# Top-2 experts of layers 0 and 1 as sorted tiles of chosen pairs, interleaved with attention units

## The diff under test

In layers 0 and 1 the 32 expert slots after the units are gone. For each chunk of 512 tokens the router's two choices are ranked on chip (a matmul with a triangular matrix and about a dozen small VectorE operations), GpSimd scatters each token's row twice to a table in HBM ordered by expert (8 indirect transfers of 128 rows), and SyncE loads it back in four groups. 15 tiles of 128 rows, each of one expert read from a register, then stand between attention units: one 128x512 gate-and-up matmul in plain f32, tanh on ScalarE, two products on VectorE, two transposes, two down matmuls, a store to HBM. GpSimd gathers two rows for each token (8 indirect transfers) and VectorE combines them. The tiles of chunk 0 follow units 91 to 105 of the layer; those of chunk 1 follow units of the next layer (157 to 171, counted from the layer's first, 128 to a layer). All weights of a layer's experts are resident. Positions of side work move accordingly. Layers 2 and 3 keep the dense form.

```diff
+LAG_TURN, LAG_BACK = 2, 4
+SPARSE = (0, 1)
+TILES_MAX = 2 * CT + NE - 1
+ROWS_MAX = (TILES_MAX + 1) * P
+W_ALL = 2 * FF + 2 * DM
...
+SPARSE_POSITIONS = {
+    ("wo", 3, 0): 71, ("norm", 1, 0): 73, ("tr", 1, 0): 75, ("rt", 0): 77, ("rk", 0): 82,
+    ("ht", 0, 0): 89, ("ht", 0, 1): 91, ("ht", 0, 2): 93, ("ht", 0, 3): 97, ("combine", 0): 114,
+    ("wo", 3, 1): 135, ("norm", 1, 1): 136, ("tr", 1, 1): 138, ("rt", 1): 140, ("rk", 1): 145,
+    ("ht", 1, 0): 153, ("ht", 1, 1): 155, ("ht", 1, 2): 157, ("ht", 1, 3): 162, ("combine", 1): 181,
+}
+TILES_AFTER = {0: [91 + i for i in range(TILES_MAX)], 1: [157 + 2 * (i // 2) for i in range(TILES_MAX)]}
...
+                    for of, c in ((l - 1, 1), (l, 0)):
+                        if of in SPARSE:
+                            for i, after in enumerate(TILES_AFTER[c]):
+                                if after == units + (l - of) * len(QUADS) * REP:
+                                    put(("tile", of, c, i))
+                    units += 1
+        if l in SPARSE:
+            continue
...
-        wd = cut(NE, 2 * DM)
-        w_stage = cut(R_STAGE, 2 * FF)
+        w_all = cut(NE * W_ALL)
+        w_of = w_all.rearrange("p (e n) -> p e n", n=W_ALL)
...
+        tile_gate = spare[0][:, 0:512].rearrange("p (a b) -> p a b", a=2)
+        tile_a = spare[0][:, 512:1024].rearrange("p (a b) -> p a b", a=2)
+        tile_at = spare[1][:, 0:512].rearrange("p (a f n) -> p a f n", a=2, f=2)
+        tile_y = spare[1][:, 512:1024].rearrange("p (a b) -> p a b", a=4)
+        back = spare[0][:, :].rearrange("p (a b) -> p a b", b=DM)
...
-            def load_expert(j):
-                sp.dma_start(w_stage[:, j % R_STAGE, :], w_gate_up[j // (NCH * NE) * NE + j % NE])\
-                    .then_inc(s_we[j % R_STAGE], 16)
-
-            def load_down(l):
-                sp.dma_start(wd[:, :, :], w_down[l]).then_inc(s_wd, 16)
+            def load_experts(l):
+                for e in range(NE):
+                    sp.dma_start(w_of[:, e, 0:2 * FF], w_gate_up[l * NE + e]).then_inc(s_we, 16)
+                sp.dma_start(w_of[:, :, 2 * FF:W_ALL], w_down[l]).then_inc(s_we, 16)
+            def load_group(ev):
+                _, l, c, i = ev
+                b, n = block_number(l, c), len(group_tiles(i))
+                if i == 0:
+                    sp.wait_ge(s_scatter, 16 * 2 * CT * (b + 1))
+                    sp.wait_ge(s_tiles_at, b + 1)
+                else:
+                    sp.wait_ge(s_side, SIDE["ht", l, c, i - 1] + 1)
+                sp.dma_start(gathered[:, 0:n * DM].rearrange("p (t d) -> p t d", d=DM),
+                             sent[i * CT * P:(i * CT + n) * P, :].rearrange("(t p) d -> p t d", p=P))\
+                    .then_inc(s_load, 16)
+            def store_tile(i):
+                t = TILES[i][3]
+                sp.wait_ge(s_ev, CHUNK["back", i] + 1)
+                sp.dma_start(made[t * P:(t + 1) * P, :], tile_y[:, i % 4, :]).then_inc(s_store[i % 4], 16)
...
+            def scatter(l, c):
+                b = block_number(l, c)
+                if b == 0:
+                    pool.wait_ge(s_zeros, 16 * (TILES_MAX + 1) // CT)
+                pool.wait_ge(s_rows_of, b + 1)
+                pool.wait_ge(s_load, 16 * CT * b)
+                for t in range(CT):
+                    for choice in range(2):
+                        pool.indirect_dma_start(
+                            sent, bass.IndirectOffsetOnAxis(ap=row_of[:, choice * CT + t:choice * CT + t + 1], axis=0),
+                            hn[:, t, :], None).then_inc(s_scatter, 16)
+            def gather(l, c):
+                b = block_number(l, c)
+                for q in range(4):
+                    pool.wait_ge(s_store[q], 16 * len([i for i, t in enumerate(TILES) if i % 4 == q and (
+                        block_number(*t[1:3]) <= b)]))
+                for choice in range(2):
+                    for t in range(CT):
+                        n = choice * CT + t
+                        pool.indirect_dma_start(
+                            back[:, n, :], None, made, bass.IndirectOffsetOnAxis(ap=row_of[:, n:n + 1], axis=0))\
+                            .then_inc(s_gather, 16)
...
+            def tile_tanh(i):
+                act.wait_ge(s_tg, i + 1)
+                if i >= 2:
+                    act.wait_ge(s_ta, i - 1)
+                act.wait_ge(s_comb, CT * block_number(*TILES[i][1:3]))
+                act.activation(tile_gate[:, i % 2, :], bank(TILE_BANKS[i][0])[:, 0:FF], ACT.Tanh, scale=0.5)\
+                    .then_inc(s_th, 1)
+            def turned_out(i):
+                act.wait_ge(s_t, CHUNK["turn", i] + 1)
+                if i >= 2:
+                    act.wait_ge(s_t, CHUNK["back", i - 2] + 1)
+                act.activation(tile_at[:, i % 2, :, :], ps_t[:, CHUNK["turn", i] % 2, 0:FF].rearrange(
+                    "p (f n) -> p f n", n=P), ACT.Copy).then_inc(s_ev, 1)
+            def back_out(i):
+                act.wait_ge(s_t, CHUNK["back", i] + 1)
+                if i >= 4:
+                    act.wait_ge(s_store[i % 4], 16 * (i // 4))
+                act.activation(tile_y[:, i % 4, :], ps_t[:, CHUNK["back", i] % 2, 0:DM], ACT.Copy, scale=0.5)\
+                    .then_inc(s_ev, 1)
...
+            def rank(ev):
+                _, l, c = ev
+                b, chunk = block_number(l, c), slice(c * CT, (c + 1) * CT)
+                dve.wait_ge(s_side, SIDE[ev] + 1)
+                dve.tensor_copy(ranks, side_bank[:, 0:(CT + 1) * NE].rearrange("p (t e) -> p t e", e=NE))\
+                    .then_inc(s_sf, 1)
+                dve.wait_ge(s_sf, SIDE[ev] + 1)
...
+                dve.tensor_copy(row_of[:, :], slot_of[:, :]).then_inc(s_rows_of, 1)
+                dve.tensor_scalar(expert_at[:, :], begun_sum, -1.0, float(W_ALL), ALU.add, ALU.mult)\
+                    .then_inc(s_tiles_at, 1)
...
+            def tile_product(i):
+                src = bank(TILE_BANKS[i][0])
+                dve.wait_ge(s_th, i + 1)
+                if i >= 2:
+                    dve.wait_ge(s_t, CHUNK["turn", i - 2] + 1)
+                dve.scalar_tensor_tensor(out=tile_a[:, i % 2, :], in0=tile_gate[:, i % 2, :], scalar=1.0,
+                                         in1=src[:, 0:FF], op0=ALU.add, op1=ALU.mult).then_inc(s_tm, 1)
+                dve.wait_ge(s_tm, i + 1)
+                dve.tensor_tensor(tile_a[:, i % 2, :], tile_a[:, i % 2, :], src[:, FF:2 * FF], ALU.mult)\
+                    .then_inc(s_ta, 1)
+            def combine_tiles(l, c):
+                b = block_number(l, c)
+                dve.wait_ge(s_gather, 16 * 2 * CT * (b + 1))
+                for choice in range(2):
+                    if choice:
+                        dve.wait_ge(s_vs, vs[0])
+                    for t in range(CT):
+                        dst = x[:, c * CT + t, :]
+                        ins = dve.scalar_tensor_tensor(out=dst, in0=back[:, choice * CT + t, :],
+                                                       scalar=wtop[:, c * CT + t, choice:choice + 1], in1=dst,
+                                                       op0=ALU.mult, op1=ALU.add)
+                        ins.then_inc(s_comb if choice else s_vs, 1)
+                    vs[0] += 0 if choice else CT
...
+                if kind == "rk":
+                    _, l, c = ev
+                    pe.wait_ge(s_chosen, RANK[ev] + 1)
+                    rows = side_bank[:, 0:(CT + 1) * NE].rearrange("p (t e) -> p t e", e=NE)
+                    pe.matmul(rows, before_b[:, :], chosen[:, :, :], start=True, stop=False)
+                    for t in range(CT):
+                        ins = pe.matmul(rows[:, t + 1:CT + 1, :], one_b[:, 0:1].to_broadcast([P, P]),
+                                        chosen[:, t:t + 1, :].to_broadcast([P, CT - t, NE]), start=False, stop=t == CT - 1)
+                if kind == "ht":
+                    _, l, c, i4 = ev
+                    pe.wait_ge(s_load, 16 * (TOGETHER[ev] + 1))
+                    for n in range(len(group_tiles(i4))):
+                        ins = pe.transpose(side_bank[:, n * P:(n + 1) * P], gathered[:, n * DM:(n + 1) * DM], ident[:, :])
...
+            def tile_gate_up(i):
+                _, l, c, t = TILES[i]
+                b = block_number(l, c)
+                _, before, before_tile = TILE_BANKS[i]
+                if t == 0:
+                    pe.wait_ge(s_tiles_at, b + 1)
+                    pe.load(tile_regs, expert_at[0:1, 0:TILES_MAX])
+                    pe.wait_ge(s_we, 16 * (NE + 1) * (l + 1))
+                pe.wait_ge(s_sf, SIDE["ht", l, c, t // CT] + 1)
+                if before >= 0:
+                    pe.wait_ge(s_e, before + 1)
+                if before_tile >= 0:
+                    pe.wait_ge(s_ta, before_tile + 1)
+                pe.matmul(bank(TILE_BANKS[i][0]), together(c, t // CT)[:, t % CT * P:(t % CT + 1) * P],
```

(186 more changed lines are left out.)

161 lines of the change are left out of this document (110 added, 51 removed), and 37 rows, old and new, of tables (POSITIONS, POSITIONS_FIRST).

## The computation

```python
def _moe(x, wr, wg, wu, wd):                      # wg, wu: (8, 128, 256); wd: (8, 256, 128)
    probs = softmax(x @ wr)
    topv, topi = top_k(probs, 2)
    topv = topv / sum(topv)
    comb = sum(one_hot(topi, 8) * topv[..., None])
    out = 0
    for e in range(8):
        h = silu(x @ wg[e]) * (x @ wu[e])
        out = out + comb[..., e:e + 1] * (h @ wd[e])
    return out

for l in range(4):
    x = clip(x + attention(rms(x, ln1_w[l]), wq[l], wk[l], wv[l], wo[l]), -100, 100)
    x = clip(x + _moe(rms(x, ln2_w[l]), wr[l], wg[l], wu[l], wd[l]), -100, 100)
```

## Baseline

| | |
|---|---|
| median of 3 runs | 1368.24 us |
| profiled execution, its own time | 1370.31 us |
| its span on the slowest core (core 6) | 1368.6 us |
| spans of the 8 cores | 1351.6 to 1368.6 us |
| granted clock of the 8 cores | 0.947 to 0.966 |
| PE busy | 1262.2 us (92%) |
| DVE busy | 949.0 us (69%) |
| ACT busy | 984.9 us (72%) |
| POOL busy | 130.9 us (10%) |
| chain that ended last, by engine | PE 61%, DVE 14%, issue 14%, ACT 8% |

### One profiled run, no edit

One profiled execution on the slowest core, in us unless ns is written; L12 is line 12 of the kernel. 1 busy time (PEld: TensorE's weight loads), 2 busy tenths in 40 slices (PEclk: granted clock), 3 DMA queues, 4 the chain that ended last, 5 costly groups with the idle time before them and its releaser, 6 DMA issues.

```text
span 1368.6 us, 25471 instructions; the slowest of 8 cores (1351.6 to 1368.6 us)
## 1 busy us (share of the span) xinstructions
PE 1262.2 (92%) x8190; PEld 1009.8 (74%) x8190; DVE 949.0 (69%) x2350; ACT 984.9 (72%) x2461; POOL 130.9 (10%) x147
## 2 busy tenths in 40 slices
PE   8888799999999989999999999889999999988897
PEld 4666667777779877677777788666777778876776
DVE  6688889767534688887665357898876644556844
ACT  4656788878756688888877466988878764646864
POOL 2352000000002210000000122100000002220002
PEclk9998999999998899999999888999999998888997
DMA  4003221001011222110100013221101001121100
GB/s 128 2 1 87 55 50 45 17 19 27 14 28 48 83 68 51 44 35 25 26 16 18 28 54 89 61 52 43 32 13 29 20 13 44 53 71 33 48 14 28
DMA packets 35650, 55.08 MB, mean 40 GB/s; under 512 B 7616, under 2 KB 16832, under 8 KB 35008
## 3 DMA queue, kind: packets, MB, share of 16 engines
q1 hardware_dynamic: 35520, 53.44, 14.7%
HBM read 32.05 MB, written 0.13 MB: 24 GB/s over the span
## 4 chain that ended last, share of the span: by engine, by line
PE 61%; DVE 14%; issue 14%; ACT 8%; POOL 1%; DMA 1%; SPq 0%; ACTq 0%; DVEq 0%; POOLq 0%
PE ps_o L2139 12%; PE ps_t L2114 10%; PE ps_s L2095 7%; PE ps_t L2177 6%; PE ps_s L2096 5%; PE ps_s L1978 4%; PE ps_s L1980 4%; PE ps_s L1979 4%; ACT arena L1190 3%; DVE ps_s L1666 2%; PE ps_o L2058 2%; DVE arena L1327 2%; DVE arena L1638 1%; DVE qs L1653 1%; ACT arena L1167 1%
## 5 line engine op out<-in xcount | busy, mean ns | idle before, releaser
L1666 DVE CUSTOM_DVE_ANT_0 ps_s<-ps_s,masks 128x1024 f32<-128x1024 f32 (+7 forms) x416 | 320.5, 782 | 95.2 <-PE ps_s L2096 93.8
L1167 ACT ACTIVATE arena<-ps_t 128x512 f32<-128x512 f32 (+3 forms) x624 | 294.5, 516 | 106.0 <-PE ps_t L2114 105.4
L1190 ACT ACTIVATE arena<-ps_s,negmax 128x1024 f32<-128x1024 f32 (+7 forms) x416 | 321.8, 774 | 38.8 <-DVE negmax L1666 34.6
L2114 PE MATMUL ps_t<-ident,arena 128*128 128x128 f32 x1920 | 281.6, 275 | 10.4 <-ACT arena L1167 4.3
L2095 PE MATMUL ps_s<-k_hi,qs 128*128 128x512 f32 (+2 forms) x624 | 243.4, 393 | 20.4 <-ACT arena L1190 18.5
L2114 PEld LDWEIGHTS ps_t<-ident,arena 128*128 128x128 f32 x1920 | 222.1, 141 | 53.2 <-issue 32.8
L2139 PE MATMUL ps_o<-arena 128*64 128x256 f32 x1920 | 231.5, 386 | 6.0 <-issue 5.7
L2096 PE MATMUL ps_s<-k_lo,qs 128*128 128x512 f32 (+2 forms) x624 | 214.6, 354 | 0.0
L2139 PEld LDWEIGHTS ps_o<-arena 128*64 128x64 f32 x1920 | 131.9, 137 | 78.6 <-issue 23.7
L2095 PEld LDWEIGHTS ps_s<-k_hi,qs 128*128 128x128 f32 x624 | 119.0, 191 | 66.9 <-issue 48.3
L1703 DVE TENSOR_TENSOR arena<-arena,ps_s 128x512 f32<-128x512 f32 (+1 forms) x112 | 72.3, 647 | 110.2 <-ACT arena L1204 106.2
(11 more groups left out here) (261 smaller groups left out, 1781.7 us busy)
## 6 DMA issues: line engine op xcount, KB each, us to landing
arena<-arena SPq DMA_DIRECT2D x316, 64.0 KB, 2.0
arena<-w_gate_up SPq DMA_DIRECT2D x56, 256.0 KB, 2.6
wqkv<-w_attn SPq DMA_DIRECT2D x28, 192.0 KB, 2.4
arena<-w_down SPq DMA_DIRECT2D x4, 1024.0 KB, 5.5
wo<-w_o SPq DMA_DIRECT2D x28, 128.0 KB, 2.1
wlay<-w_layer SPq DMA_DIRECT2D x4, 133.0 KB, 4.4
hT<-u_feat SPq DMA_DIRECT2D x2, 256.0 KB, 4.3
x<-u_tok SPq DMA_DIRECT2D x1, 512.0 KB, 6.5
```

What stands on the lines that cost most here:

```text
L1167: act.activation(prob_t[:, quad, p, hh, k0:k1, :], ps_t[:, ch % 2, 0:(k1 - k0) * P].rearrange("p (k n) -> p k n", n=P), ACT.Copy).then_inc ...
L1190: act.activation(prob[:, n % R_PROB, 0:w], scores_of(n, 0, w), ACT.Exp, scale=-1.0, bias=negmax[:, n % R_ROW:n % R_ROW + 1], accum_out=row ...
L1666: dve.tensor_tensor_reduce(out=scores_of(n, 0, w), in0=scores_of(n, 0, w), in1=mask, scale=1.0, scalar=3e38, op0=ALU.add, op1=ALU.min, acc ...
L2114: ins = pe.transpose(ps_t[:, ch % 2, k % CT * P:(k % CT + 1) * P], prob[:, n % R_PROB, k * P:(k + 1) * P], ident[:, :])
```

## Forecast, written ahead of the run

The prediction took TensorE to bound the early layers' expert stage, busy all 20 us of its window. It summed 1368 - 194 + 72 + 26 = 1272, less a few us for the saved low clock: 1267 us, range 1228 to 1318.

## Timing with the edit

Change in run time: +9.8%.

The changed kernel takes 1500.49 us (median) where the kernel before takes 1368.93 us in the same runs: ratio 1.098, 95% interval 1.096 to 1.100, slower. In some runs the cores of one die show a lower granted clock than those of the other and the time is longer, so the ratio is taken from the runs without that; the seven runs of the kernel before that stand beside the first four experiments all show it mildly (0.98 against 0.945), and so does one of the two runs without the row trips. The profiled execution took 1511.47 us, with a span of 1509.7 us on core 1.

A forecast was written before the change was run, and what follows sets the result against it.

The forecast's parts named there:

- All three terms of the sum: Dense expert work removed, 194 us; tiles added on TensorE, 72 us; load on other engines and row-trip waits, 26 us.
- The removed term: Dense expert stage of layers 0 and 1: 192 products at 0.43 us, 128 down matmuls at 0.11, 97 us a layer.
- The tiles' term: Added on TensorE: 60 tiles of about 1.2 us, gate-and-up taken at 0.65 us, 72 us in all.
- The waits, "26 us": Added among attention units: 10 us for chunk 1's load on busy DVE and ACT, 16 us for row-trip waits.
- the trips: Rank, 8 scatters, load; 8 gathers, combine: in-order engines wait some 4 us in each of four blocks, 16 us.
- the load on VectorE and ScalarE: Chunk 1's tile evictions and ranking fall where DVE and ACT are already 17 to 18 of 20 us busy: 10 us.
- the long units had slack on ScalarE: Chunk 0's tiles: three ACT evictions of about 0.4 us a tile fit the slack of the long units.
- The strongest way to a slower kernel: Tanh on ACT: two table loads at 1.283 us in each of 60 tiles, 154 us, about 1400 us; slower 0.04.
- GpSimd's indirect transfers would stand in line: Within the slower case of about 1400 us: 64 indirect transfers wait behind ACT's table loads; no size of their own.

The follow-up runs named there:

- the first four experiments: Changed kernel without experts of layers 0 and 1: 1284.43 us; with tiles' transposes and down matmuls one slot later: 1448.75; without row trips: 1461.44; last two edits together: 1401.55.

## Afterwards

### Why the prediction was wrong

1267 us was forecast (range 1228 to 1318) and 1500 us measured: the wrong side, and by 233 us. All three terms of the sum were off, each the same way. The main cause: the dense expert slots gave back only 84 to 90 us where 194 were forecast, as a serial chain of 57 us a layer stood hidden under their matmuls. The sparse form then cost some 221 us (1505 less the 1284 without experts) where 98 were put down, 104 of it in waits.

**The removed term, "97 us for each layer, nearly all on the path", is the main miss: 194 us forecast, 84 to 90 measured.** The whole dense form was worth 84 us, for both layers together: with its 32 slots a layer left empty in the old schedule the kernel took 1275 us against 1359, and the changed kernel with the experts of both layers and their weights left out took 1270 us, 90 us less. Between the last unit of layer 0 and the first of layer 1 there were 102.7 us, and 56.6 us remained when the experts' work was gone. The prediction took a stretch in which TensorE is busy all the time for a stretch that TensorE's expert work sets. It also held the last units' products, the output sum, router, norms and first projections at the layer's boundary, a chain over four engines that needs 57 us when nothing runs beside it (at a granted clock of 0.64) and had been hidden under the expert matmuls. In the changed kernel this work stands among the units instead: the first 29 units of the next layer take 63 us instead of 42 even with no expert, ranking, trip or weight load left. TensorE is busy 52 of those 63 us and VectorE 51, against 35 each of 42 in the kernel before: there is more work, and no engine is full.

The prediction's sum also read its rows badly. A record of 0.43 us for a 128x512 split-precision matmul was taken as its cost, but records overlap. The timeline of the kernel before:

```profile
472.21 0.43 PE L1979 MATMUL ps_s<-h_lo,wg_hi 128*128 128x512 f32 x1
472.47 0.43 PE L1980 MATMUL ps_s<-h_hi,wg_lo 128*128 128x512 f32 x1
472.74 0.43 PE L1978 MATMUL ps_s<-h_hi,wg_hi 128*128 128x512 f32 x1
```

One starts every 0.26 us: 192 x 0.26 = 50 us, not 83. The down matmuls went the other way, since each plain f32 matmul is two records (the trace has 832 of them for 416 in the program): 256 records a layer, one every 0.13 us, are 33 us, not 14. Together 83 us a layer on TensorE, against the 97 of the prediction, and even of these only 42 us a layer came out of the time.

**The tiles' term, 1.2 us a tile and 72 us in all, was too small.** With the row trips left out and the tiles' transposes one slot later, so that TensorE was busy 72 of 75 us over 15 tiles among long units, the kernel still took 1402 us, 117 us more than the 1284 us without experts. A 128x512 plain f32 matmul is two records too; one piece of the chain of waits of the changed kernel, a tile's gate and up:

```profile
328.13 0.86 PE ps_s L2569 x2
```

0.86 us, where the prediction took 0.65 us, worked down from the mean of a group whose 16 records it read as 16 matmuls, though they were 8. With two transposes (0.41 us) and two down matmuls (four records, 0.71 us) a tile comes to some 1.8 to 2.0 us; the tiles' records on TensorE, each counted until the next one starts, are 27 us for 15 tiles, 108 us in all. Against the 166 us that TensorE lost, sorting saved only 58 us of its work, before any wait.

**The waits, "26 us", were 104 us.** Moving the tile's transposes one slot later saved 56 us (an estimated 1505 us for the changed kernel on that chip, 1449 measured), leaving out the row trips 44 us, both together 104 us. The prediction had priced the trips (16 us; 44 measured, at 10 us of GpSimd for eight transfers, twice a chunk) and the load on VectorE and ScalarE, but had no term for the ring of PSUM buffers: a tile's transposes came directly behind an attention unit's into the same two buffers, whose eviction stands in ScalarE's order behind the new unit's exponential. It said that the long units had slack on ScalarE. They had, in busy time (51 of 102 us); the latency of maximum, exponential, tanh and eviction, 3 us in a row at a tile, is not busy time, and at a distance of two slots too few matmuls stood ahead of the transposes to cover it. TensorE was idle for 1.96 us of it at the tile that was looked at, and one slot more took 27 us out of 15 such tiles, 1.8 us each.

**The strongest way to a slower kernel was the wrong one.** The prediction named for it, at about 1400 us, that tanh and the exponentials would reload ScalarE's tables, at 1.283 us each. The changed kernel has no table load at the line of the tanh; it has 11 loads in all, where the kernel before had 19. By the Trainium skill ("ScalarE: Activation LUTs", Table sets), which lists tanh in the set anchored by exp, none is due, and the trace agrees. That GpSimd's indirect transfers would stand in line, which it named beside it, was real.

The sum by experiments on one chip, in us: 1371 before, less 87 for the dense form, plus 117 for tiles, ranking and combine, plus 104 for waits, gives 1505; it closes by construction, as the 1505 is the estimate from the ratio of the two kernels and the last term is counted from it. Left open: how much of the 44 us on the trips is GpSimd's issue, how much the landing and the loads, and how much the gather's standing beside the burst of weights; they were only taken away together. Whether side work placed better would give back part of the some 21 us at the next layer's first 29 units wasn't tried.

### What to carry to other kernels

A stage with a busy engine is not priced by that engine's work alone: before removing the work, ask what else stands in the stage and how long its chain takes with nothing beside it; running the stage empty answers it at once (here 57 of 103 us stayed). When work is interleaved into a pipelined loop, check each shared PSUM ring: what stands directly ahead in the ring, whose eviction frees it, and what that engine must do first; one slot more of distance was worth 56 us here. Take a matmul's cost from the spacing of starts in a full stretch, and count its records against the program, since plain f32 ones come in two.

### What the runs showed of the hardware

- Plain f32 matmuls appear as two records each: 120 for 60 gate-and-up matmuls of 128x512, a pair taking 0.86 us; split-precision ones of the same size start 0.23 us apart at a granted clock of 1.00 and 0.26 us apart in the dense stretch.
- GpSimd issues an indirect transfer of 128 rows of 512 bytes in 0.95 us (gather) to 1.12 us (scatter) and needs 0.27 us between two; the last of eight scatters landed 2.4 us later with nothing but scatters beside it, the last of eight gathers 4.5 us later beside 3 MB of weights. The Trainium skill ("DMA: Bandwidth & Descriptors", Anatomy of one DMA) gives 2.0 us plus bytes / 436e3 for a transfer from GpSimd, by which 64 KB take an estimated 2.15 us: the scatter's 2.41 us lies 0.26 us above it.
- TensorE's granted clock, by stretch: 1.00 over the tiles when their transposes had no wait ahead of them, 0.95 with the waits, 0.64 in the emptied dense slots, where TensorE was busy 26 of 57 us. Gaps alone don't account for it: in the dense stretch itself, with TensorE busy 101 of 103 us, it was 0.86.
